# One wait per max matmul instead of one wait per pair, in an eight-stage attention kernel

### What does this kernel compute?

```python
for i in range(L):
    q, k, val = jnp.split(h @ W_qkv[i], 3, axis=-1)          # reshaped to (b, s, H, DH)
    kr = (r @ W_r[i]).reshape(s_len, H, DH)
    AC = jnp.einsum('bqhd,bkhd->bhqk', q + u, k)
    BD = jnp.einsum('bqhd,khd->bhqk', q + v, kr)
    prob = jax.nn.softmax((AC + BD) * inv_sqrt_d, axis=-1)
    vec = jnp.einsum('bhqk,bkhd->bqhd', prob, val).reshape(b, s_len, H * DH)
    h = layer_norm(h + vec @ W_o[i], ln1_g[i], ln1_b[i])
    ff = jax.nn.relu(h @ W_ff1[i] + b_ff1[i]) @ W_ff2[i] + b_ff2[i]
    h = layer_norm(ff, ln2_g[i], ln2_b[i])
```

### What does the change do?

A semaphore `mx_red` counts the reductions. The one wait in front of a pair, for the count that frees both of its banks, is replaced by two waits, each in front of its matmul and for the count that frees that matmul's bank. The second wait is for the same count as the one wait was; the first is for one reduction less. Nothing else is touched.

```diff
                 at = 2 * (16 * m + t)
-                need(pe, mx_red, at - 1)
                 for h in range(2):
+                    need(pe, mx_red, at - 2 + h)
                     hs = slice(64 * h, 64 * h + 64)
                     last = nc.tensor.matmul(mxp[:, (at + h) % 3, :], q_hi[hs, s, half * HALF + j * 128:half * HALF + (j + 1) * 128],
                                             k_hi[hs, s, c * HALF:(c + 1) * HALF], start=True, stop=True)
                 last.then_inc(mx_mm, 1)
```

### What does the profiler show before the change?

The page is one execution under the profiler, slowest core; times in us unless marked ns, Lnnn a source line. Parts: engine busy times, 40 slices in busy tenths (PEclk is TensorE's granted clock), DMA queues, the critical chain, the costliest instruction groups (busy, mean ns, idle before and its releaser), DMA issues.

```text
span 3471.5 us, 53873 instructions
## 1 busy us (share of the span) xinstructions
PE 3278.6 (94%) x18016; PEld 1796.7 (52%) x18016; DVE 2695.9 (78%) x6043; ACT 1684.9 (49%) x2119; POOL 2144.8 (62%) x1595
## 2 busy tenths in 40 slices
PE   5998999999999999999999999999999999999996
PEld 4774555555455455545555455555555454555542
DVE  6877888787878777786778878787778868787783
ACT  4774445444454444444454444544454444544443
POOL 3224777666667666676667656676567656676663
PEclk9999999999999999999999999999999999999998
DMA  2313222221132212221132112221222211322120
GB/s 89 95 54 104 55 55 79 73 56 46 49 92 61 50 44 68 85 61 39 43 91 64 48 43 73 82 55 43 55 69 80 48 50 46 99 65 49 46 58 19
DMA packets 334675, 215.31 MB, mean 62 GB/s; under 512 B 178808, under 2 KB 279288, under 8 KB 333368
## 3 DMA queue, kind: packets, MB, share of 16 engines
q1 hardware_dynamic: 324896, 177.27, 20.1%
q10 hardware_dynamic: 9504, 34.61, 2.5%
HBM read 173.68 MB, written 37.03 MB: 61 GB/s over the span
## 4 chain that ended last, share of the span: by engine, by line
PE 79%; DVE 13%; issue 3%; ACT 2%; POOL 2%; DMA 1%; SPq 0%; DVEq 0%; ACTq 0%; POOLq 0%
PE sc L560 25%; PE pv L574 22%; PE mxp L544 9%; PE sc L521 8%; DVE junk L990 3%; PE sc L592 3%; PE sc L582 2%; PE sc L599 2%; DVE acc L1009 1%; PE sc L606 1%; POOL acc L1134 1%; PE sc L532 1%; DVE q_lo L980 1%; DVE xtok L881 1%; PE sc L534 1%
## 5 line engine op out<-in xcount | busy, mean ns | idle before, releaser
L1134 POOL TENSOR_TENSOR acc<-acc,probs 128x512 f32<-128x512 f32 x1024 | 1421.3, 1394 | 582.6 <-ACT probs L807 474.4
L990 DVE CUSTOM_DVE_ANT_0 junk<-mxp,c_all 128x512 f32<-128x512 f32 x2048 | 1326.1, 686 | 390.6 <-PE mxp L544 386.1
L807 ACT ACTIVATE probs<-sc 128x1024 f32<-128x1024 f32 x1024 | 1050.8, 1027 | 560.2 <-PE sc L560 492.6
L574 PE MATMUL pv<-probs,v_slot 128*64 128x512 f32 x4096 | 935.4, 598 | 0.0
L1009 DVE TENSOR_TENSOR acc<-acc,probs 128x512 f32<-128x512 f32 x512 | 740.5, 1446 | 48.7 <-POOL acc L1134 8.7
L1127 POOL TENSOR_TENSOR acc<-probs 128x512 f32<-128x512 f32 x256 | 324.6, 1290 | 443.2 <-ACT probs L807 443.1
L560 PE MATMUL sc<-q_hi,k_hi 64*128 64x512 f32 x2048 | 455.2, 435 | 105.8 <-DVE k_lo L977 53.9
L574 PEld LDWEIGHTS pv<-probs,v_slot 128*64 128x64 f32 x4096 | 271.3, 136 | 502.9 <-issue 499.0
L544 PE MATMUL mxp<-k_hi,q_hi 64*128 64x512 f32 x2048 | 482.9, 465 | 1.0 <-DVE mx L990 1.0
L560 PE MATMUL sc<-q_row,k_row 64*128 64x512 f32 x2048 | 418.4, 397 | 9.1 <-DMA q_row<-m_hi 9.1
L560 PE MATMUL sc<-q_hi,k_lo 64*128 64x512 f32 x2048 | 420.1, 400 | 0.0
(11 more groups left out here) (179 smaller groups left out, 3206.7 us busy)
## 6 DMA issues: line engine op xcount, KB each, us to landing
c_all<-c_scratch SPq DMA_DIRECT2D x128, 512.0 KB, 4.1
v_scratch<-st_val ACTq DMA_DIRECT2D x64, 512.0 KB, 2.6
v_slot<-v_scratch SPq DMA_DIRECT2D x128, 256.0 KB, 3.5
rb<-reciprocal_scratch SPq DMA_DIRECT2D x128, 256.0 KB, 4.0
q_row<-m_hi SPq DMA_DIRECT2D x1024, 0.5 KB, 2.0
w_raw<-in_W_qkv SPq DMA_DIRECT2D x64, 128.0 KB, 2.8
hid<-route_scratch SPq DMA_DIRECT2D x8, 1024.0 KB, 6.8
w_raw<-in_W_r SPq DMA_DIRECT2D x64, 64.0 KB, 2.7
```

The source lines that it names most:

```text
L574: last = nc.tensor.matmul(pv[64 * h:64 * h + 64, :], v_slot[:, s, kt, 64 * h:64 * h + 64], probs[:, i, h, :], start=(kt == 0), stop=(kt == 7))
L807: nc.scalar.activation(probs[:, step % 4, :, :], sc[:, r:r + 2, :], ACT.Exp, scale=SCALE).then_inc(exp_done, 1)
L990: nc.vector.tensor_tensor_reduce(junk[:, (at + h) % 3, :], mxp[:, (at + h) % 3, :], c_all[:, h, c * HALF:(c + 1) * HALF], -1.0, 3.0e38, AL ...
L1134: nc.gpsimd.tensor_tensor(acc[:, n % 2, half, h, :], acc[:, n % 2, half, h, :], probs[:, i, h, :], ALU.add).then_inc(add_done[half][h], 1)
```

### How long did it take before?

| | |
|---|---|
| time, median of 3 runs | 3474.16 us (3468.22 to 3474.91) |
| profiled execution: its own time, its span | 3473.68 us, 3471.5 us |
| PE busy | 3278.6 us (94%), 18016 matmuls |
| DVE busy | 2695.9 us (78%) |
| POOL busy | 2144.8 us (62%) |
| ACT busy | 1684.9 us (49%) |
| granted TensorE clock, mean | 0.982 of full speed |

### What was expected?

VectorE was taken to set the pace where the change acts, TensorE carrying most of the last-ending chain. About 0 removed and one hidden wait on 1024 pairs added summed to about 0: 3472 us, range 3449 to 3488 us.

### What happened to the run time?

Run time stayed within half a per cent, down by 0.15%.

| | before | after |
|---|---|---|
| time, median of 20 runs | 3473.36 us (3468.22 to 3477.61) | 3467.94 us (3460.75 to 3474.08) |
| profiled execution, span | 3471.5 us | 3462.3 us |
| TensorE's idle time in front of max pairs | 229.4 us | 100.7 us |

The ratio of after to before is 0.9985, 95% interval 0.9978 to 0.9992: 0.15% faster, 5.4 us. Single runs of one kernel differ by more than that, so the two spans by themselves say little.

A forecast was written before the change was run, and what follows sets the result against it.

The forecast's parts named there:

- The second matmul alone needs this same 0.34 us: After a release the next scores follow 0.34 us behind; the second max matmul alone was said to need that too.
- the 0.11 us a round of the forecast's faster case: Next work moves up 0.34 - 0.23 = 0.11 us once a round, at most 225 rounds: 25 us, 3449 us; faster: chance 0.28.
- the 0.11 us for each free pair of its slower one: Wait between matmuls breaks their side-by-side start; 350 free pairs pay 0.11 us each, 39 us: 3505 us; slower: chance 0.21.
- The half that ends last gains nothing: In TensorE's array after a release, the later half gains nothing and the free half runs ahead without use: about 0 removed.
- VectorE sets the pace: At the max pairs, two VectorE reductions of 0.69 us make 1.37 us a pair; TensorE idles before 674 pairs, 229 us.
- One wait on 1024 pairs, which the queue should hide: The added cost on TensorE: one more wait for each of 1024 pairs, expected to be hidden by the queue.
- VectorE starts no sooner: The second matmul waits for the same count as before and alone signals VectorE, so VectorE's start was to stay unchanged.

### Why the time hardly moved, and why the forecast of no change held

The forecast was 3472 us with no change to speak of, on the ground that the second matmul of a pair sets everything that follows. The measured median is 3467.94 us against 3473.36 us, a ratio of 0.9985 (0.9978 to 0.9992). That is a small gain, clear of no change. The mechanism held for most pairs; the gain came from a wait that the forecast had left out. That 3472 us lies a little below the kernel before comes from no term of its sum, and is no forecast of this gain.

The main cause that so little came of it is shown: the change gives the first matmul of a pair a head start that nobody is told of. It took 128.7 of 229.4 us of TensorE's idle time in front of the pairs away; but in pairs without another wait the second matmul ended 550 to 556 ns after its release (the end of the reduction that it waits for) before and 550 to 555 ns after, and VectorE was signalled by that one alone. The trial the other way confirms it: with a kernel that left all 229.0 us of that idle time in place and only moved another wait, that for the projected halves of q and k, ahead of the scores, the time was 3468.77 us, the same gain within the noise (0.9986, 0.9977 to 0.9995). And when each matmul signalled VectorE by itself, the kernel with the head start took 3458.08 us, and one without it (but with the projection's wait moved ahead) 3466.04 us.

For the larger part of the 5 us that did come the cause is shown as well: three of sixteen pairs have a second wait, for the projection, in front of their first matmul. There the wait for VectorE was an instruction of its own, 51 ns or more, and the first weight load came 115 ns behind the release where others have 53 ns. The change hangs the wait that counts on the second matmul, which has no other: from release to end 554 ns in place of 644. Moving the projection's wait ahead of the scores, without the change, gave 556 ns and, within the noise, the same time. Attention has 64 units of four rounds, each with four pairs; summed over the rounds that differ by less than 0.4 us, they became 5.8 us shorter with the change, and 3.3 us shorter with only this wait moved. The difference would fit the few ns at every blocked pair that are told of below, whose cause is open.

Point by point:

- "The second matmul alone needs this same 0.34 us, because the next matmul of its half queues behind it": right in effect for the pairs with one wait. The 0.34 us is counted from the start of the pair; from the release it is about 0.40 us, as the first load comes 0.05 us behind the release. After the change the first load of a blocked pair comes 0.2 to 0.47 us ahead of the release (not the 0.69 us of a whole reduction), the halves of the array run out of step, and the last half ends when it ended before: the values follow the start of the second max matmul by 0.43 us in a round of either trace. So neither the 0.11 us a round of the forecast's faster case nor the 0.11 us for each free pair of its slower one appeared: in the median the four rounds of a unit became 8 to 99 ns shorter, none longer. The Trainium skill states that matmuls in distinct row groups run concurrently and start about 4 ns apart (TensorE: Matmul & The Clock Gate, Part 3: Packing small matmuls — row/col tiling). The trace agrees for the kernel before: the two starts of a blocked pair lie 3 to 4 ns apart, in the median.
- "The half that ends last gains nothing": this step missed, for the pairs at t = 0, 4 and 8 (the first, fifth and ninth of a unit), by 90 ns each. The two waits in front of one matmul were in the code and were not costed; the profile's 135 waits put to "issue" were all of this kind, while the 539 others named VectorE. The Trainium skill states that an instruction which waits on several engines may have event-semaphore instructions put in front of it (Perfetto Trace Analysis, Identifying Dependency Chains). The trace agrees: 649 such instructions from the helper that makes these waits, and 460 with the projection's wait moved.
- "VectorE sets the pace: two reductions of 0.69 us make 1.37 us a pair": only nearly. Inside a pair the second reduction starts 0.62 us behind the first, over the first one's read-out and without any wait, so that two of them make 1.23 us. Where blocked pairs follow each other the pair took 1.30 us: before each of them VectorE stood about 70 ns (from the end of a reduction's read-out to the start of the next reduction it was -13 ns, inside a pair -83 ns). The pace was set by the loop of release, matmul, signal and reduction. So TensorE's 550 ns from release to end are part of the loop; with the head start and a separate signal for each matmul the pair took 1.22 us.
- "One wait on 1024 pairs, which the queue should hide": right. With the later of the two counts waited for in front of both matmuls, so that nothing starts earlier, the kernel took 3474.54 us, ratio 0.9999 (0.9991 to 1.0008).
- "VectorE starts no sooner": it started about 95 ns sooner behind its last read-out at the second pair of a unit's third round, about 27 ns at that of the second, and about 8 ns sooner at the blocked pairs with one wait. The first two are the two-wait effect. For the 8 ns the traces show that they appear also when only the signal is split; no run separates their cause, and they would explain the 19 ns by which the first rounds of the units became shorter.

Open: moving the projection's wait (0.9986) and splitting the signal (0.9977) gave 0.9978 together and not the product. In the rounds, too, 3.3 us and 6.0 us made 7.0 us together; at the first pair of a unit each of the two shortened the same gap by the same 27 ns, and the rest of the overlap was not isolated. And the kernel with both the head start and the separate signals gained 15 to 17 us by its times, where its rounds, summed over those that changed by less than 0.4 us, were 25.6 us shorter in each of its two traces. The rounds that changed by more were 7.7 and 9.5 us longer in sum, and nearly all of these differ in TensorE's clock, as told below; what decides where the clock falls was not isolated.

### What carries over to other kernels?

Before an engine is let off a wait, ask which event the next engine waits for: here the matmul that started early and signalled late gained nothing, and did gain once the signal was split together with the wait. Idle time that vanishes from the profile is no gain by itself: here 129 us went, and a kernel that only moved the projection's wait had the same gain without losing any. In a tight loop between two engines give the wait that comes last an instruction that carries no other wait, and do the waits that are long met on an earlier instruction.

### What did the hardware show beside?

Single rounds of the same work took about 1 to 2 us more or less in one execution than in another, also with the late count waited for twice, which changed nothing else. This goes with TensorE's clock: of the 256 rounds in each of the seven other traces, 103 in all differ from the kernel before by more than 0.4 us, and in 101 of these the time spent at the lower clock differs to the same side; in the other 1689 it does not differ. One such round, from the windows of the two profiles (stretch, us, busy us of PE, PEld, DVE, ACT and POOL, then the granted clock), after:

```profile
1915.00:1919.60 4.60, 2.79 (x21) 1.91 (x22) 4.43 (x12) 2.01 (x4) 3.24 (x3) 1.00 0.00 0
1919.60:1923.00 3.40, 3.40 (x18) 2.59 (x18) 2.47 (x8) 2.05 (x2) 2.20 (x2) 0.51 0.09 5
```

and before:

```profile
1919.70:1924.00 4.30, 2.59 (x21) 1.80 (x22) 4.18 (x8) 2.01 (x4) 3.07 (x3) 1.00 0.00 0
1924.00:1927.00 3.00, 3.00 (x26) 1.93 (x24) 2.88 (x12) 2.40 (x3) 1.69 (x2) 1.00 0.06 6
```

In both TensorE had just stood for VectorE, 1.80 us after and 1.71 us before. In the first the clock then fell to about half (the lower of its levels, 1.2 in place of 2.4 GHz), and the scores followed each other at 0.43 us; in the second it stayed, at 0.23 us. From the first score to the first values matmul that round took 8.48 and 7.09 us. Inside the rounds the profiled executions held 99 us of the lower clock before and 82 us after the change, and 109 and 113 us in the two traces of the kernel with the head start and the separate signals. This is where a part of its 25.6 us went; whether the shorter rounds themselves bring the lower clock on is not shown. The mean granted clock of the changed kernel's 20 runs went from 0.974 (3472.93 us) to 0.984 (3460.75 us), but not in the order of the times throughout.
